# Renumbering the contraction of a float32 LoRA linear layer: 256u+2p+e in place of 8p+t

## The diff under test

The 1024 places of the contraction are split over 8 steps and 128 partitions. Before, partition p of step t holds place 8p+t; after, with t = 2u+e, it holds 256u+2p+e. The same numbering is used for x, W and A, so the sums have the same terms. The x blocks are loaded so that one partition gets, for each u and r, 64 floats in a row (256 bytes) in place of 256 floats (1024 bytes); A comes in 4 pieces of 128 bytes a partition in place of one of 512. VectorE's transpose reads with a step of 2 floats in place of 8, and writes with a step of 2 in place of 1. TensorE loads x, high and low, with a step of 2 floats in place of 1, and W for its transposes with a step of 2 in place of 8. The elementwise operations on the turned x still run over contiguous memory.

```diff
--- before.py
+++ after.py
@@ -42,6 +42,8 @@
     NQ = P // Q
     KT = K // P
     KJ = K // NQ
+    E = 2
+    U = KT // E
     PER = P // T
     TILES = BATCHES // PER
     RR = PER * R
@@ -59,11 +61,11 @@
 
 
     x_rows = x.rearrange("n t k -> (n t) k")
-    x_blocks = x_rows.rearrange("(m r b) (j f) -> m j b r f", r=NQ, b=Q, j=NQ)
+    x_blocks = x_rows.rearrange("(m r b) (u j f) -> m j b u r f", r=NQ, b=Q, u=U, j=NQ)
     x_tiles = x_rows.rearrange("(m p) k -> m p k", p=P)
     out_tiles = out.rearrange("n t k -> (n t) k").rearrange("(m p) k -> m p k", p=P)
     W_chunks = W.rearrange("(c p) k -> c p k", p=P)
-    A_slots = lora_As.rearrange("s (p t) r -> s p (t r)", t=KT)
+    A_slots = lora_As.rearrange("s (u p e) r -> s p u (e r)", u=U, e=E)
     slots_dram = slot_of_batch.rearrange("(o n) -> o n", o=1)
     bias_dram = bias.rearrange("(o n) -> o n", o=1)
 
@@ -87,10 +89,10 @@
         slots = sb("slots", [1, BATCHES], I32)
 
         x_nat = sb("x_nat", [P, 2, K])
-        x_blk = sb("x_blk", [P, 2, NQ, KJ])
-        x_turned = sb("x_turned", [P, 2, KT, P])
-        x_hi = sb("x_hi", [P, 2, KT, P], F32R)
-        x_lo = sb("x_lo", [P, 2, KT, P], F32R)
+        x_blk = sb("x_blk", [P, 2, U, NQ, KJ // U])
+        x_turned = sb("x_turned", [P, 2, U, P, E])
+        x_hi = sb("x_hi", [P, 2, U, P, E], F32R)
+        x_lo = sb("x_lo", [P, 2, U, P, E], F32R)
         A_raw = sb("A_raw", [P, 2, PER, KT * R])
         B_raw = sb("B_raw", [Q, 2, O])
         B_split = sb("B_split", [P, 2, O], F32R)
@@ -186,6 +188,9 @@
         def A_of(b):
             return A_raw[:, b].rearrange("p n (t r) -> p t n r", t=KT)
 
+        def of_step(part, b, t):
+            return part[:, b, t // E, :, t % E]
+
         def W_part(buffer, at, c, n):
 
             return buffer[:, KT // 2 * n:KT // 2 * (n + 1), at + P * c:at + P * (c + 1)]
@@ -201,7 +206,7 @@
                     sp.wait_ge(x_turned_done, m - 1)
                 for j in range(NQ):
                     sp.dma_start(x_blk[Q * j:Q * (j + 1), b],
-                                 x_blocks[bass.ds(m, 1), j].rearrange("m b r f -> (m b) r f")
+                                 x_blocks[bass.ds(m, 1), j].rearrange("m b u r f -> (m b) u r f")
                                  ).then_inc(x_blk_loaded[b], 16)
 
             def load_A(m, b):
@@ -211,7 +216,8 @@
                 of = [sp.value_load(slots[0:1, bass.ds(m * PER + n, 1)], min_val=0, max_val=SLOTS - 1)
                       for n in range(PER)]
                 for n in range(PER):
-                    sp.dma_start(A_raw[:, b, n], A_slots[bass.ds(of[n], 1)].rearrange("s p f -> (s p) f")
+                    sp.dma_start(A_raw[:, b, n].rearrange("p (u f) -> p u f", u=U),
+                                 A_slots[bass.ds(of[n], 1)].rearrange("s p u f -> (s p) u f")
                                  ).then_inc(A_loaded[b], 16)
                 return of
 
@@ -343,8 +349,9 @@
                 if reused(m):
                     dve.wait_ge(x_hi_done, m - 1)
                     dve.wait_ge(x_lo_done, m - 1)
-                nc.vector.transpose(x_turned[:, b].rearrange("p t (r b) -> p t r b", r=NQ),
-                                    x_blk[:, b].rearrange("p r (a t) -> p t r a", t=KT)).then_inc(x_turned_done, 1)
+                nc.vector.transpose(x_turned[:, b].rearrange("p u (r b) e -> p (u r) e b", r=NQ),
+                                    x_blk[:, b].rearrange("p u r (a e) -> p (u r) e a", e=E)
+                                    ).then_inc(x_turned_done, 1)
 
             def x_low(m, b):
                 dve.wait_ge(x_hi_done, m + 1)
@@ -444,12 +451,12 @@
 
                 def high(part, A):
                     left, right = before * A, behind * A
-                    return pe.matmul(bank[:, at - left:at + count + right], part[:, b, t],
+                    return pe.matmul(bank[:, at - left:at + count + right], of_step(part, b, t),
                                      WA_hi[:, t, W_at - left:W_at + count + right],
                                      start=(t == 0 and part is x_hi), stop=(t == KT - 1 and part is x_lo))
 
                 def low():
-                    return pe.matmul(bank[:, at:at + count], x_hi[:, b, t], W_lo[:, t, first:first + count],
+                    return pe.matmul(bank[:, at:at + count], of_step(x_hi, b, t), W_lo[:, t, first:first + count],
                                      start=False, stop=False)
 
                 return lambda: high(x_hi, 2 * RR), low, lambda: high(x_lo, RR)
@@ -471,7 +478,7 @@
                     pe.wait_ge(W_lo_done, c - PASSES + 1)
                 for t in range(KT):
                     last = pe.transpose(W_passes[c % PASSES][t // (KT // 2)][:, P * (t % (KT // 2)):P * (t % (KT // 2) + 1)],
-                                        W_nat[:, c].rearrange("p (k t) -> p t k", t=KT)[:, t], ident[:, :])
+                                        W_nat[:, c].rearrange("p (u k e) -> p u e k", u=U, e=E)[:, t // E, t % E], ident[:, :])
                 last.then_inc(W_turned, 1)
 
             def inputs_of(m):
```

## The computation

```python
# x (128, 64, 1024), W (1024, 1024), b (1024), lora_As (32, 1024, 16), lora_Bs (32, 16, 1024), all float32
def layer(x, adapter_mapping, W, b, lora_As, lora_Bs):
    base_out = jnp.einsum('bti,oi->bto', x, W) + b
    A = lora_As[adapter_mapping]
    Bm = lora_Bs[adapter_mapping]
    lora_h = jnp.einsum('bti,bir->btr', x, A)
    lora_out = jnp.einsum('btr,bro->bto', lora_h, Bm)
    return base_out + lora_out * 2.0

out = x + layer(x, itok_B_0_23, W, b, lora_As, lora_Bs)
```

## Where the time went without the edit

| | |
|---|---|
| median of 3 runs | 799.77 us (797.55 to 799.81) |
| span of the profiled execution | 795.0 us |
| TensorE matmul busy | 782.7 us (98%) |
| VectorE busy | 536.1 us (67%) |
| ScalarE busy | 226.7 us (29%) |
| DMA read and written | 88.09 MB, 33.55 MB: 153 GB/s over the span |
| DMA queue of SyncE, of ScalarE (share of 16 engines) | 47.8%, 10.4% |

### One profiled run, no edit

How to read it: one execution, slowest core, us unless ns; L and a number is a source line. 1 busy time by engine, 2 the same in 40 slices (tenths; PEclk the granted TensorE clock), 3 DMA queues, 4 the chain that set the end, 5 groups by cost and what they waited for, 6 DMA issues and landing times.

```text
span 795.0 us, 15213 instructions
## 1 busy us (share of the span) xinstructions
PE 782.7 (98%) x4864; PEld 780.8 (98%) x4864; DVE 536.1 (67%) x1042; ACT 226.7 (29%) x274; POOL 3.5 (0%) x12
## 2 busy tenths in 40 slices
PE   5999999999999999999999999999999999999997
PEld 5999999999999999999999999999999999999997
DVE  6876766766766767667667667667667677676663
ACT  4431331331331322322322313313313223223230
POOL 1000000000000000000000000000000000000000
PEclk9999999999999999999999999999999999999999
DMA  9675475574575664664654655755745646646522
GB/s 280 160 189 158 120 185 147 130 185 134 143 178 129 155 174 119 168 165 118 179 161 119 182 153 124 185 146 131 182 132 149 177 122 162 171 117 175 155 67 103
DMA packets 79280, 121.81 MB, mean 153 GB/s; under 512 B 10403, under 2 KB 59940, under 8 KB 79270
## 3 DMA queue, kind: packets, MB, share of 16 engines
q1 hardware_dynamic: 69762, 88.12, 47.8%
q10 hardware_dynamic: 9508, 33.57, 10.4%
HBM read 88.09 MB, written 33.55 MB: 153 GB/s over the span
## 4 chain that ended last, share of the span: by engine, by line
PE 97%; DVE 2%; DMA 0%; ACT 0%; issue 0%; ACTq 0%; DVEq 0%
PE acc L447 63%; PE acc L452 30%; PE acc L464 4%; DVE W_lo L423 0%; DMA bias_raw<-in_L_cond_b 0%; DVE B_split L416 0%; DVE x_turned L346 0%; DVE out_sb L397 0%; PE acc L473 0%; DVE x_lo L353 0%; DVE B_split L363 0%; ACT x_hi L289 0%; ACT bias_hi L319 0%; PE spare L473 0%; DVE h_turned L378 0%
## 5 line engine op out<-in xcount | busy, mean ns | idle before, releaser
L447 PE MATMUL acc<-WA_hi,x_hi 128*128 128x364 f32 (+1 forms) x1536 | 343.2, 328 | 0.4 <-DVE W_lo L423 0.4
L447 PE MATMUL acc<-WA_hi,x_lo 128*128 128x364 f32 (+1 forms) x1536 | 335.3, 323 | 0.0
L452 PE MATMUL acc<-W_lo,x_hi 128*128 128x364 f32 (+1 forms) x1536 | 328.1, 319 | 0.0
L447 PEld LDWEIGHTS acc<-WA_hi,x_hi 128*128 128x128 f32 x1536 | 261.7, 189 | 0.8 <-issue 0.8
L452 PEld LDWEIGHTS acc<-W_lo,x_hi 128*128 128x128 f32 x1536 | 259.9, 188 | 0.0
L447 PEld LDWEIGHTS acc<-WA_hi,x_lo 128*128 128x128 f32 x1536 | 256.2, 189 | 0.0
L289 ACT ACTIVATE x_hi<-x_turned 128x1024 fp32r<-128x1024 f32 x64 | 67.8, 1060 | 535.8 <-PE acc L447 526.3
L372 DVE TENSOR_REDUCE h_rows<-acc 64x16 f32<-64x32 f32 x128 | 24.2, 189 | 213.6 <-PE acc L447 211.5
L346 DVE STREAM_TRANSPOSE x_turned<-x_blk 128x1024 f32<-128x1024 f32 x64 | 143.3, 2238 | 0.0
L397 DVE TENSOR_TENSOR out_sb<-acc,x_nat 128x364 f32<-128x364 f32 (+1 forms) x192 | 86.7, 507 | 10.3 <-PE acc L464 8.1
L353 DVE TENSOR_TENSOR x_lo<-x_turned,x_hi 128x1024 fp32r<-128x1024 f32 x64 | 78.4, 1225 | 4.2 <-ACT x_hi L289 2.2
(11 more groups left out here) (21 smaller groups left out, 48.4 us busy)
## 6 DMA issues: line engine op xcount, KB each, us to landing
x_blk<-in_x SPq DMA_DIRECT2D x256, 128.0 KB, 4.3
x_nat<-in_x SPq DMA_DIRECT2D x64, 512.0 KB, 4.8
out<-out_sb ACTq DMA_DIRECT2D x63, 512.0 KB, 5.2
A_raw<-in_L_cond_lora_As SPq DMA_DIRECT2D x128, 64.0 KB, 2.5
B_raw<-in_L_cond_lora_Bs SPq DMA_DIRECT2D x128, 64.0 KB, 4.5
W_nat<-in_L_cond_W SPq DMA_DIRECT2D x8, 512.0 KB, 6.3
out<-out_sb ACTq DMA_DIRECT2D x2, 182.0 KB, 2.4
out<-out_sb ACTq DMA_DIRECT2D x1, 148.0 KB, 1.9
```

What stands on the lines that cost most here:

```text
L447: return pe.matmul(bank[:, at - left:at + count + right], part[:, b, t], WA_hi[:, t, W_at - left:W_at + count + right], start=(t == 0 and ...
L452: return pe.matmul(bank[:, at:at + count], x_hi[:, b, t], W_lo[:, t, first:first + count], start=False, stop=False)
```

## Measured

Change in run time: +0.43%.

| | before | after |
|---|---|---|
| median | 797.91 us (796.40 to 799.81, 6 runs) | 801.29 us (800.26 to 802.67, 6 runs) |
| ratio, 95% interval | | 1.0043, 1.0026 to 1.0059 |
| repeated on another occasion | 797.88 us (17 runs) | 801.57 us (6 runs), 1.0051, 1.0036 to 1.0065 |
| span of the profiled execution | 795.0 us | 800.9 us; 798.8 us when repeated |

The change made the kernel about 0.45% slower.

A forecast was written before the change was run, and what follows sets the result against it. The prediction took TensorE, busy 98% of the span, as the bound. To 799.8 us it added 6 us for the later start plus a few tight windows, giving 806 us, range 796 to 875.

The forecast's parts named there:

- TensorE bounds the kernel: Whole kernel: TensorE is busy 98% of the span, so a shorter turn of x by VectorE buys nothing.
- A step of two costs next to nothing and stays hidden behind the matmuls: TensorE's loads of x: a step of two floats adds next to nothing, judged by W transposes' loads, 204 against 189 ns.
- The price of a small piece: Transfers of x blocks and A: 45 ns per new piece, 11.1 us for 3072, barely fitting a tile's 12.1 us.
- the slow case of about 860 us: Transfers of a tile: at 55 ns per piece a tile takes 13.1 us, thus about 860 us in all.
- The start grows by up to 6 us: Start, loads back to back: x blocks and A grow by about 5 us; some 6 us at most reach TensorE.
- The other gain that the prediction allowed, faster transposes of W: Start: with transfers wholly hidden, faster W transposes and turns give back 2 to 4 us, making 796 us.
- likely half: Start: the share of the extra transfer time for x blocks and A that was expected to reach TensorE.

## Looking back

### Why the direction was right and the reason wrong

**The main cause.** The changed kernel is slower because TensorE loads x with a step of 2 floats. The step alone, put into the kernel before with its old transfers, took 800.85 us against 797.64 (ratio 1.0046); the changed kernel has 1.0043, and 1.0051 when repeated. With the small pieces and the new numbering kept, and the step of the loads back at 1 because VectorE turns x in two halves, the kernel took 797.25 us against 797.88 (0.9992, interval to 1.0000). A load rose from 188 to 189 ns to 194 to 196, the distance between matmuls from 160.6 to 161.5 ns, and 4608 x 0.9 ns is 4 us.

**TensorE bounds the kernel: right.** It is 98% busy before and after. VectorE's turn got 1.0 us shorter 64 times (2238 to 1239 ns) and gave nothing in the steady part, as forecast.

**"A step of two costs next to nothing and stays hidden behind the matmuls": the step that failed.** The cost per load is small, 5 to 8 ns, and most of it is hidden, but not all: 0.9 ns reach the distance between two matmuls. TensorE is the bound, so even 0.9 ns counts 4608 times. With a step of 4 floats the load grew by 142 ns and the distance by 72. The argument rested on the transposes of W, where W is read with a step of 8 floats and a load takes 204 ns on average. Loads of x with a step of 8 took 338 ns and the kernel 1177.85 us, so those rows do not price a load of x. They even order the steps the other way: the shortest load of the transposes took 185 ns with W at a step of 8, and 194 ns at a step of 2. Their row names ident and W_nat without saying which of the two the load fetches; that stays open. A row of another instruction was taken as a price without asking whether it does the same work.

**The price of a small piece: mis-sized.** A straight line through a 4 KB piece (163 ns) and the mix of 1024 and 512 bytes (73 ns) gave 55 ns, and I took 45. Measured were 26 ns over both kinds, by the time that passed. So the transfers of a tile took about 7.5 us of its 12.1 us (2.5 for the large pieces, as in the kernel before, 3.5 for the x blocks, 1.5 for A), and the slow case of about 860 us had no ground. The 73 ns were no fixed price per piece: x blocks and A together moved at 183 GB/s as pieces of 1024 and 512 bytes, and the stretch in which the x blocks passed as 256 byte pieces moved 171 GB/s (0.60 MB, of which at most 0.52 MB are theirs), while whole rows got over 400. What holds the x blocks at half the rate is not shown here. The transfers of x blocks go to 32 partitions at a time and those of whole rows to 128, which would fit, but it was not tried. The Trainium skill, in "DMA: Bandwidth & Descriptors", under "Specifications", wants 512 bytes or more for line rate. By it the 128 and 256 byte pieces should run below the 400 GB/s of whole rows, and their stretches do, at 85 and 171 GB/s; but the 183 GB/s of the pieces of 512 and 1024 bytes show that something other than their size already held them back. The Trainium skill, in "DMA: Bandwidth & Descriptors", under "Why small descriptors are slow", counts 256/32 + 3 = 11 cycles for a 256 byte piece; at that page's 850 MHz this is an estimate of 13 ns, against at most 27 ns measured for the x blocks (3.5 us x 16 / 2048).

**"The start grows by up to 6 us": wrong.** With the small pieces and a step of 1 nothing was lost (0.9992). W did arrive later: the matmuls waited 4.2 us for it at the start in place of 2.1, in both profiles of the changed kernel. But turn and copies of the first tile were over earlier (VectorE began the low part of W at 11.23 us in place of 11.95), and the 1.0 and 0.4 us for which TensorE had waited for VectorE to write the low part of W are gone. In the repeated profile the first matmul with x began at 16.22 us against 16.11, and the second tile's sums stood at 43.14 us against 42.84. So the shorter turn took a wait off TensorE at the start about where the later W put one on. The other gain that the prediction allowed, faster transposes of W, did not come: eight of them, placed between matmuls with x, took 1.05 us before and 1.11 us after, both at full clock. The term was loosely added up as well: of about 5 us of extra transfers "likely half" was to reach TensorE, and the sum took 6 us.

In some executions the idle before 15.9 us (1.7 us, with TensorE busy for 1.3 of the 3 us from 14 to 17 us) is followed by 3.4 us at a granted clock of 0.50, which puts those sums at 45.29 us; such a stretch is worth about 2 us. The Trainium skill tells in "TensorE: Matmul & The Clock Gate", under "Part 1: The HAM clock gate", of a clock that is set by how busy the engine has been. The idle ahead of the stretch agrees.

**The size.** Forecast were 6 us more, all of it from the start and the transfers, none from the loads. Measured were 3.4 us (3.7 us when repeated), and the loads alone account for them: 4 us by the distance between matmuls. The direction came out right by another mechanism, which is luck.

### What to carry to other kernels

On an engine that is the bound, an access pattern is part of the price of each instruction. Look for a change in the mean of its rows to the nanosecond, but take the price from the distance between instructions and multiply that by the count: here a load grew by 5 to 8 ns and the distance by 0.9. When data have to be interleaved for one engine's sake, undo the interleaving on an engine with time to spare. Here two half turns of 687 ns write what TensorE reads well, and cost less than the one turn of 2238 ns; against the kernel before this gained nothing that is clear of noise (0.9992), as VectorE was not the bound. Small transfer pieces are priced at the stretch in which they run alone, not by a line from larger ones. Nearly three times the pieces cost nothing that could be measured here, where the transfers took 7.5 of a tile's 12.1 us; what they cost when the two come near each other was not tried.

### What the runs showed of the hardware

- TensorE's loads of x, 128x128 in 4 byte floats, took 189, 194, 331 and 338 ns at steps of 1, 2, 4 and 8 floats: a cliff between 2 and 4, and nearly nothing beyond it. A matmul with its load started every 160.6, 161.4, 232.5 and 239.6 ns, so about half of what the load grew by shows beyond the cliff, and less before it.
- ScalarE's copy of 128x1024 shows the same cliff: 1060 ns written at a step of 1, 1132 at 2, 2069 at 4, 2184 at 8. VectorE's subtraction, written and in one of its inputs read at that step, took 1225, 1227, 2070 and 2223 ns. VectorE's 32x32 turns of 1024 floats a partition took 2238 ns when read with a step of 8 floats, and 1239 when both sides have a step of 2. The Trainium skill speaks in "SBUF — State Buffer", under "Door 1: The DMA port swizzle", of 16 byte lines that need two hits each for full bandwidth. A step of 2 floats is two hits a line and a step of 4 one, and the cliff lies just there. The same passage of the Trainium skill names 4 fp32 as how far one can step for free; here a step of 4 floats took the load from 189 to 331 ns, and the measurement decides.
- A step of 2 is not free even so: 5 to 8 ns of a load of 188.
